# Graph layer: ScalarE copies eight gathered rows beside each of 48 pairs, for three more tiles

**Profile.** The page is one execution under the profiler, slowest core; times in us unless marked ns, Lnnn a source line. Parts: engine busy times, 40 slices in busy tenths (PEclk is TensorE's granted clock), DMA queues, the critical chain, the costliest instruction groups (busy, mean ns, idle before and its releaser), DMA issues.

```text
span 1052.4 us, 26013 instructions
## 1 busy us (share of the span) xinstructions
PE 842.9 (80%) x5665; PEld 774.2 (74%) x5665; DVE 892.3 (85%) x3372; ACT 645.4 (61%) x2571; POOL 777.1 (74%) x832
## 2 busy tenths in 40 slices
PE   4996688788978888879788888878887788777776
PEld 2775687777867778778778877768777677776775
DVE  5868689788987999898899899989888889886795
ACT  3983576655766675757575767575757564645452
POOL 7777777777777777777777777777777777777770
PEclk9998779877787878797988798888788967676675
DMA  9967333323233333333333333333333333323330
GB/s 227 275 193 220 77 86 79 94 77 98 79 94 84 82 96 85 95 85 93 83 95 85 89 85 86 96 82 88 89 87 91 87 91 87 91 78 99 86 94 26
DMA packets 90005, 105.60 MB, mean 100 GB/s; under 512 B 30130, under 2 KB 72272, under 8 KB 89840
## 3 DMA queue, kind: packets, MB, share of 16 engines
q0 software_dynamic: 27200, 57.86, 21.0%
q1 hardware_dynamic: 46560, 27.91, 9.3%
q10 hardware_dynamic: 16080, 18.08, 5.9%
HBM read 90.89 MB, written 12.88 MB: 99 GB/s over the span
## 4 chain that ended last, share of the span: by engine, by line
POOL 40%; DVE 24%; issue 17%; ACT 5%; DMA 3%; PE 2%; ACTq 1%; DVEq 1%; POOLq 0%; SPq 0%
POOL gath L532 40%; DVE z L713 7%; DVE z L699 4%; ACT gel L874 3%; DMA gath<-p_table,src_all 2%; DVE z L618 2%; DVE onehot L555 1%; DVE nt L670 1%; DVE nt L668 1%; DVE nt L666 1%; DVE z L640 1%; ACT edge_t L859 1%; DVE z L597 1%; DVE bn_v L732 1%; DVEq L562 1%
## 5 line engine op out<-in xcount | busy, mean ns | idle before, releaser
L532 POOL DMA_INDIRECT gath<-p_table,src_all x754 | 711.8, 944 | 229.9 <-issue 226.6
L874 ACT ACTIVATE gel<-z 128x128 f32<-128x128 f32 x800 | 235.3, 301 | 100.5 <-DVE z L618 47.7
L1071 PE MATMUL agg_ps<-onehot,gel 128*128 128x80 f32 x1600 | 228.7, 296 | 64.4 <-ACT gel L909 61.0
L1071 PEld LDWEIGHTS agg_ps<-onehot,gel 128*128 128x128 f32 x1600 | 212.2, 208 | 86.8 <-issue 48.4
L1064 PE MATMUL pre_ps<-win_q,edge_t 128*128 128x128 f32 x1664 | 246.2, 314 | 13.2 <-ACT edge_t L859 7.1
L1064 PEld LDWEIGHTS pre_ps<-win_q,edge_t 128*128 128x128 f32 x1664 | 240.0, 230 | 15.4 <-ACT edge_t L859 14.6
L713 DVE SCALAR_TENSOR_TENSOR z<-z,nt,agg_ps 128x128 f32<-128x128 f32 x792 | 243.7, 340 | 1.7
L909 ACT ACTIVATE gel<-z 128x512 f32<-128x512 f32 x198 | 123.0, 628 | 195.8 <-DVE z L699 193.7
L618 DVE TENSOR_TENSOR z<-pre_ps,gath 128x512 f32<-128x512 f32 x192 | 123.0, 671 | 70.5 <-DMA gath<-p_table,src_all 61.5
L874 ACT ACTIVATION_READ_ACCUMULATOR gel<-z 128x1 f32 x800 | 154.6, 193 | 0.0
L699 DVE TENSOR_TENSOR z<-z,agg_ps 128x512 f32<-128x512 f32 x198 | 135.9, 686 | 3.3
(11 more groups left out here) (146 smaller groups left out, 1011.0 us busy)
## 6 DMA issues: line engine op xcount, KB each, us to landing
x_s<-p_table SPq DMA_DIRECT2D x1546, 0.5 KB
edge_t<-in_rbf_t ACTq DMA_DIRECT2D x104, 128.0 KB
gath<-p_table,src_all POOLq DMA_INDIRECT x754
x_u<-in_x SPq DMA_DIRECT2D x51, 121.0 KB
out<-out_u SPq DMA_DIRECT2D x51, 121.0 KB
x_s<-in_x SPq DMA_DIRECT2D x12, 512.0 KB, 5.9
win_q<-q_table ACTq DMA_DIRECT2D x104, 40.0 KB
p_table<-gel SPq DMA_DIRECT2D x12, 256.0 KB, 4.0
```

Of the source, the lines that this page charges most:

```text
L532: pool.indirect_dma_start(out=gath[:, par, h, t, :], out_offset=None, in_=p_table, in_offset=bass.IndirectOffsetOnAxis(ap=(src_all[:, g * ...
L874: ins = nc.scalar.activation(gel[:, h, t, :], z[:, par, h, t, :], ACT.Square, accum_out=ssum[:, par, 2 * h * GT + t:2 * h * GT + t + 1])
L1071: return nc.tensor.matmul(win_ps[:, h, 0:WIN], gel[:, h, t, :], onehot[:, slot, t, :], start=start, stop=(t == GT - 1), skip_group_check=True)
```

**Timings so far.**

| | before |
|---|---|
| median of three runs | 1055.32 us (1054.58 to 1055.69) |
| the profiled execution, its span | 1054.24 us, 1052.4 us |
| busy: PE, DVE, ACT, POOL | 842.9, 892.3, 645.4, 777.1 us |
| chain that ended last | POOL 40%, DVE 24%, issue 17%, ACT 5%, DMA 3% |
| indirect gathers of `p_table` rows | 754 |
| copies of single rows by SyncE | 1546 |

**Computes.**

```python
h = jnp.maximum(_layernorm(x, axis=-1), 0.0)
...
edge_attr = rbf @ rtm_w.T + rtm_b
xf = layernorm(x @ ntm_w.T + ntm_b, norm_g, norm_b)
i, j = (edge_index[0], edge_index[1])
cat = jnp.concatenate((xf[i], xf[j], edge_attr), axis=-1)
h = layernorm(cat @ l1_w.T + l1_b, ln_g, ln_b)
m = jax.nn.gelu(h, approximate=False) @ l2_w.T + l2_b
agg = jax.ops.segment_sum(m, j, num_segments=x.shape[0])
return agg @ mtn_w.T      # added to x
```

**Patch.** Three more tiles, the last ones of groups 38, 70 and 102, are no longer gathered by GpSimd. ScalarE copies their rows, eight in each of the pairs 2 to 49: it reads eight row numbers ahead of the first gelu, and issues three copies after the first half gelu, three after the second and two after the third. SyncE keeps its 32 rows a pair, and loads the row numbers of 16 tiles instead of 13. The wait for the second group's sums of squares, which stood ahead of the third half gelu, stands ahead of the first.

```diff
+ACT_ROWS, ACT_TILE = 8, len(ROW_TILES)
+ROW_TILES += [(2 * (ROWS_FROM + P // ACT_ROWS * (j + 1) + 1), GT - 1) for j in range(3)]
 LEFT_OVER = EDGES - (REAL_TILES - 1) * P
-ROW_COUNTS = [P] * WHOLE_ROW_TILES + [LEFT_OVER]
+ROW_COUNTS = [P] * WHOLE_ROW_TILES + [LEFT_OVER] + [P] * 3
...
-            for n in range(first, min(first + ROWS_A_PAIR, sum(ROW_COUNTS)), ROW_BATCH):
+            for n in range(first, min(first + ROWS_A_PAIR, sum(ROW_COUNTS[:ACT_TILE])), ROW_BATCH):
...
+            def row_numbers(p):
+
+                if not results or not ROWS_FROM <= p < ROWS_FROM + 3 * P // ACT_ROWS:
+                    return []
+                if p == ROWS_FROM:
+                    act.wait_ge(row_i_in, 16 * len(ROW_TILES))
+                j, row = divmod(ACT_ROWS * (p - ROWS_FROM), P)
+                j += ACT_TILE
+                _, starts = nc.values_load_multi_w_load_instructions(
+                    row_i[:, j, row:row + ACT_ROWS], engines=[mybir.EngineType.Activation], min_val=0, max_val=NODES - 1,
+                    skip_runtime_bounds_check_because="sources are numbers of nodes, as the gathers take them")
+                return [(j, row + k, start) for k, start in enumerate(starts)]
+
+            def bring(some):
+
+                for j, row, start in some:
+                    act.dma_start(row_s[row:row + 1, j, :], p_table[bass.ds(start, 1), :]).then_inc(row_in[j], 16)
+
             def pair(p, par, first, warm):
...
-                gelu(p, par, 0)
+                numbers = row_numbers(p)
+                act.wait_ge(ssum_ready, 2 * p + 2)
+                act.wait_ge(z_ready, 4 * p + 1)
+                gelu_half(par, 0, 0)
+                bring(numbers[0:3])
+                act.wait_ge(z_ready, 4 * p + 2)
+                gelu_half(par, 0, 1)
                 if isinstance(p, int) and p == PAIRS - 3:
-                    act.wait_ge(ssum_ready, 2 * p + 2)
                     for a in range(2):
                         late_squares(2 * p + 2, a)
                         late_gelu(2 * p + 1, a)
+                        if a == 0:
+                            bring(numbers[3:ACT_ROWS])
                 else:
-                    gelu(p, par, 1)
+                    bring(numbers[3:6])
+                    act.wait_ge(z_ready, 4 * p + 3)
+                    gelu_half(par, 1, 0)
+                    bring(numbers[6:ACT_ROWS])
+                    act.wait_ge(z_ready, 4 * p + 4)
+                    gelu_half(par, 1, 1)
```

More of the change, by code:

```diff
@@ L94 @@
 ROW_TILES.append(((REAL_TILES - 1) // GT, (REAL_TILES - 1) % GT))
+ACT_ROWS, ACT_TILE = 8, len(ROW_TILES)
+ROW_TILES += [(2 * (ROWS_FROM + P // ACT_ROWS * (j + 1) + 1), GT - 1) for j in range(3)]
 LEFT_OVER = EDGES - (REAL_TILES - 1) * P
-ROW_COUNTS = [P] * WHOLE_ROW_TILES + [LEFT_OVER]
+ROW_COUNTS = [P] * WHOLE_ROW_TILES + [LEFT_OVER] + [P] * 3
 ROW_BATCH = 8
-assert ROW_TILES[-2][0] < ROW_TILES[-1][0] and len(ROW_TILES) <= X_RING * CT and ROWS_A_PAIR % ROW_BATCH == 0
+assert max(ROW_TILES)[0] < GROUPS and len(ROW_TILES) <= X_RING * CT and ROWS_A_PAIR % ROW_BATCH == 0
 assert not {g for g, _ in ROW_TILES} & set(VIRTUAL) and all(t >= HALF for _, t in ROW_TILES)
@@ L909, in gelu_half @@
                 nc.scalar.activation(gel[:, h, t, :], z[:, par, h, t, :], ACT.Gelu).then_inc(gelu_ready, 1)
[L911 to L917, removed]
             def relu(i):
```

**Predicted.** The prediction took GpSimd's full stream of gathers to bound the kernel: 1055.3 us less 3.75 us for three gathers, plus about half a microsecond not covered, gives 1052.1 us, with a range of 1049.5 to 1059.0 us.

**Outcome.** About level: a run takes 0.2% less time than it did.

The kernel after takes 1053.32 us, the median of 16 runs (1052.53 to 1055.46), against 1055.27 us for the kernel before (16 runs beside them). The ratio is 0.998 with a 95% interval of 0.9974 to 0.9987: faster by about 2 us, of the 3.75 us that three gathers take on GpSimd.

The account below looks back on a forecast made before the run.

Parts of the forecast that it names:

- The gathers, 3 x 1.25 us: On GpSimd, three gathers fewer, in groups 38, 70 and 102, at 1.25 us each: 3.75 us less.
- The copies fit between the gelus: On ScalarE, 384 row copies, about 4.0 us a pair, mostly fit in idle gaps and beside gelus of 0.63 us.
- Half a microsecond not covered: Where a ReLU makes ScalarE late, last gelu about 0.6 us late, mostly covered by VectorE; about half a microsecond added.
- The strongest way to the other side: ScalarE's copies overflow gaps, VectorE frees buffers late, GpSimd stands still: 9.6 us over 48 pairs, 1061 us; slower: chance 0.25.

**Why the prediction came near, and where it was too large.**

**The gathers, 3 x 1.25 us.** The edges are worked off in 104 groups of eight tiles, two groups to a pair, and GpSimd gathers in that order. The prediction took GpSimd for the engine that sets the end and put every gather removed at 1.25 us. On GpSimd that held: from the first gather to the last its row took 940.44 us before and 936.66 us after, 3.78 us less. As a term of the time it was mis-sized: some 2.5 us, not 3.75. Of the three gathers only those of groups 38 and 70 count. VectorE last waits for a gather in group 99, at 993.3 us of 1052.4; the third tile is in group 102, and what is behind that wait is a chain of VectorE, ScalarE and TensorE that finds its rows already there. That is the main cause of the missing half of the gain, 1.25 of 1.8 us, and it was shown from both sides: six gathers taken out of groups 100 to 102 let GpSimd end 7.5 us earlier relative to its start and changed the time by a ratio of 0.9997 (0.9986 to 1.0008), while six taken out of groups 30 to 80 made the kernel 7.07 us faster, 1.18 us each. With ScalarE bringing only the first two tiles the ratio to the kernel before was 0.9981 (0.9971 to 0.999), no worse than the 0.998 with three. The prediction read GpSimd's busy share and its idle time over the whole span, 754 gathers with nothing but issue between them, and did not ask where the reader of the gathers last waits for one.

**The copies fit between the gelus.** Forecast: about 4.0 us of ScalarE a pair, in gaps of 1.16, 1.59 and 1.06 us ahead of a pair's second, third and fourth gelu, and beside gelus of 0.63 us. That mostly held. In the trace after, the issue goes on beside the gelus, and of the gelus that wait, VectorE released 145 (178.3 us in all; before 150 with 193.7 us); ten started late behind copies, 5.7 us in all. The Trainium skill, "DMA: Bandwidth & Descriptors", section "Issuing engines are not separate DMA queues", says that starting DMAs from several engines at once saves only the time of issue. The trace agrees as far as it goes, for issue time is what was moved: 1.25 us of GpSimd a tile against some 58 us of a ScalarE that had nearly all of them to spare (16 pairs of 3.6 us: 0.55 us for the load of the row numbers, the median of 48, and in pair 49 1.26 us for three copies and 1.80 us for five).

**Half a microsecond not covered.** The size was near, the place was another, so that the fit of this term is luck. The prediction laid it to pairs in which a ReLU makes ScalarE late, with a gelu about 0.6 us late. Such gelus are there: the ten late ones are all in pairs with a ReLU, six of them late by 0.56 to 0.57 us. VectorE's waits for ScalarE's squares grew as well, from 19.1 us to 40.9 us over the kernel, but its waits for gathers fell by more, from 61.5 to 27.6 us, and no loss of time is seen from it: with the copies made and all gathers kept, the kernel took 1055.74 us against 1055.34 us, a ratio of 1.0004 (0.9995 to 1.0013). The one place where copies are seen to delay the chain to the end is pair 49. Five of them are issued ahead of squares that VectorE waits for, take 1.80 us, and put the next sum 0.56 us back, behind the last wait for a gather, where nothing covers it: from the sum after that wait to the end of the span it is 59.1 us before and 59.7 us after. Taking these copies out did not give it back. Without the eight copies of that pair the ratio to the kernel before was 0.9975 (0.9962 to 0.9987), not told apart from 0.998; its trace waits 0.51 us for a gather of group 101 instead, and the same part takes 59.6 us.

**The strongest way to the other side** was that ScalarE frees VectorE late and GpSimd stands still for its buffers. It did not happen: after the change GpSimd waited for VectorE 2.4 us in all, against 3.3 us before, and never over 0.3 us at a time, which is also the gap between gathers that wait for nothing.

The sum by what the runs showed: 2.5 us for two gathers, nothing for the third, less the 0.6 us by which the part behind the last wait is longer in the trace after, so 1.9 us; measured were 1.95 us by the medians. The 0.6 us come from one execution of each kernel.

**What to carry to other kernels.**

When work is taken off an engine that is busy without a gap, look for the last place where its consumer still waits for it. Here what was removed ahead of that wait counted nearly in full (1.18 of 1.25 us a gather) and of what was removed behind it nothing was seen, however full the engine looked; so spend the relief on the early part. Then look again, as the last wait can move: with the row of gathers shorter, a gather of group 101 held VectorE up for 0.51 us in one trace where before the change none did. An issue that runs beside a computing instruction of the same engine is nearly free as long as the next one waits for somebody else: 384 copies that replaced nothing changed the time by a ratio of 1.0004 (0.9995 to 1.0013). But in the tail, where the order differs, look at each place anew for a consumer that waits right behind it, as in pair 49.

**What the runs showed of the hardware.**

The row numbers cost ScalarE less than they cost SyncE: the load of eight takes 0.55 us (median of 48) on ScalarE and 0.79 us (median of 194) on SyncE. A gather can land much later than others: the last one of group 101, in the kernel without the eight copies of pair 49, started at 1007.43 us and landed 5.67 us later, where the last gather of group 99 before the change took 3.28 us. It was no single case: in the six traces that gather the whole of that group, its last gather landed 5.5 to 6.1 us after its start. The chain that ended last, of the kernel without these copies (start, duration, what):

```profile
1007.43 5.67 DMA gath<-p_table,src_all
...
1013.22 0.56 DVE z L621
```

Why this gather is slow was not tried.
